# Last stage of a Perceiver layer: ELU of one group over the next, three buffers of split weights, mixed expert order, five expert tiles copied to SBUF

## The chip, the cores and the metric

The kernel runs on one core of one Trainium2 chip. The metric is the device time in microseconds of one execution; for the kernel before, three runs gave 1479.3, 1480.64 and 1482.27 us, median 1480.64. One further execution was profiled.

## The reference

The layer takes 512 tokens `x` of width 512 and 8192 context rows, and adds three parts to `x`, each after a layer norm.

```python
def _layernorm(x, axis=-1, eps=1e-05): ...
# 1: cross attention, 16 heads of 32, softmax over 8192 keys
x = x + xattn(_layernorm(x), ctx, ctx, Wq, bq, Wk, bk, Wv, bv, Wo, bo)
# 2: causal linear attention, token by token
q = jax.nn.elu(x @ Wq + bq) + 1.0
k = jax.nn.elu(x @ Wk + bk) + 1.0
s = s + jnp.einsum('bhd,bhm->bhdm', k_i, v_i)
z = z + k_i
values = jnp.einsum('bhd,bhdm->bhm', q_i, s) / (jnp.einsum('bhd,bhd->bh', q_i, z) + 1e-06)
x = x + (values @ Wo + bo)
# 3: mixture of 8 experts, two per token
logits = jnp.einsum('bsh,eh->bse', tokens, router_w) + router_b
top_p, top_i = jax.lax.top_k(jax.nn.softmax(logits), 2)
w = top_p / (jnp.sum(top_p, axis=-1, keepdims=True) + EPS)
y_all = jnp.einsum('nh,ehd->ned', x, expert_weights)
x = x + (sum over the two chosen experts of w * y)
```

## The kernel before

Three functions follow each other. `project_context` projects the context, `attend` does the cross attention; neither is touched. `finish`, the last 253 us of the profiled execution, does everything behind the softmax: the output projection of the cross attention, the linear attention and the experts. Each engine has its own program there, written out by hand in order, and semaphores tie them together; the order in the code is the order on the engine.

**Products.** Every matmul of full width is done with split numbers: each operand is a high part (`whi`, `xhi`) rounded to the fast format and a low part (`wlo`, `xlo`), and three of the four products are summed (`TERMS`). A tile of 128 tokens by 512 columns takes 4 chunks x 3 terms = 12 matmuls. Weights arrive by DMA in a ring of three raw buffers (`load`, SyncE); ScalarE makes the high part (`split_high`, L1180), GpSimd subtracts it to make the low part (`split_low`, L984). The thirteen weight matrices are numbered in order of use: 0 the output weights of cross attention, 1 to 4 value, query, key and output of the linear attention, 5 to 12 the experts. The split parts live in two buffers each (`w % 2`), so matrix w can be split only when matrix w - 2 has been used.

**Tokens.** They are worked on in four tiles of 128. After an output projection a tile is added to `x4` (`add`), normed on VectorE with one square root on ScalarE (`norm`, `root`), transposed on TensorE (`transpose`, L1017) and split by ScalarE and VectorE (`transposed`, `transposed_low`).

**ELU.** Query and key are projected transposed (L1065), in eight groups, one PSUM bank each: four of the queries, four of the keys. `elu(a) + 1` is exp(min(a, 0)) + relu(a). For each group VectorE clamps (L1335), ScalarE takes exp and relu (L1227, L1228), VectorE adds the two (L1339), and only then clamps the next group. The keys are then transposed back by TensorE (L1071) and copied by ScalarE (L1231).

**Linear attention.** For each token tile c: `causal_scores` (L1083), the mask on VectorE (L1345), `sums` (L1096 and L1100 with the state of the tiles before, L1105 for the new state), division (L1353 on VectorE, L993 on GpSimd).

**Experts.** `expert_tile(n)` computes expert n // 4 on token tile n % 4, for all 32 pairs (L1143); no tokens are gathered. Tile n goes to bank `Y_BANKS[n % 7]`, so seven results can stand in PSUM, and tile n waits from n = 7 on for the sum of tile n - 7 (`y_added`). VectorE multiplies each result by the token's coefficient for that expert and adds it to `x4` (L1442). The coefficients come from the router (L1162, logits transposed at L1170) by a row of small VectorE instructions (L1393 to L1435). Tiles 0 to 2 stand before the router on TensorE, tile 3 between the router and the transposes of the logits.

Of the kernel before, what the change touches and what calls it, by code (L numbers as in the profile page):

```python
# [22 lines left out]
P = 128  # L23
# [814 lines left out]
def finish(nc, ins, out, ident, ones, selectors, o_part, den_d):  # L838
# [9 lines left out]
    RING = 3  # L848
    with ExitStack() as ctx:
# [3 lines left out]
        def sem(name):  # L853
# [3 lines left out]
        whi = sb("w_high", [P, 2, C, D], F32R)  # L857
        wlo = sb("w_low", [P, 2, C, D], F32R)
# [18 lines left out]
        den4 = sb("den4", [P, 4, P])  # L877
        den_sum = sb("den_sum", [P, P])
        den_inv = den4[:, 0, :]
        rden = sb("rden", [P, S])  # L880
# [3 lines left out]
        rows = sb("bias_rows", [1, 3, D])  # L884
# [7 lines left out]
        lgT = sb("logitsT", [E, S])  # L892
# [27 lines left out]
            "a_ps", "a_ready", "lin_ps", "lin_out", "rec_ready", "state_ps", "state_ready"))  # L920
        rt_ps, lgT_ready, logit_ps, negmax, exps, y_ps, y_added, stored = (sem(n) for n in (
# [39 lines left out]
        def _(pool):  # L961
# [19 lines left out]
            def split_low(w):  # L981

                pool.wait_ge(w_hi, w + 1)
                pool.tensor_tensor(wlo[:, w % 2], raw[:, w % RING], whi[:, w % 2].bitcast(F32), ALU.subtract).then_inc(w_lo, 1)  # L984

# [15 lines left out]
        def _(pe):  # L1001
            TERMS = ((0, 0), (0, 1), (1, 0))

            def out_projection(t, b, w, row):

                for c in range(C):
                    for n, (i, j) in enumerate(TERMS):
                        pe.matmul(bank[b][:, :], (ahi, alo)[i][:, c, tokens(t)], (whi, wlo)[j][:, w % 2, c, :],  # L1008
                                  start=c == 0 and n == 0, stop=False)
# [21 lines left out]
            def linear_values(t):  # L1031
# [4 lines left out]
                for c in range(C):  # L1036
                    for n, (i, j) in enumerate(TERMS):
                        pe.matmul(bank[4 + t][:, :], (xhi, xlo)[i][:, c, tokens(t)], (whi, wlo)[j][:, LINEAR_V % 2, c, :],  # L1038
# [18 lines left out]
            for k in range(2):  # L1057
                w = LINEAR_Q + k
                pe.wait_ge(w_lo, w + 1)
                for g in range(C):  # L1060
                    if k:
                        pe.wait_ge(v_ready, g + 1)
                    for c in range(C):
                        for n, (i, j) in enumerate(TERMS):
                            m = pe.matmul(bank[4 * k + g][:, :], (whi, wlo)[j][:, w % 2, c, tokens(g)], (xhi, xlo)[i][:, c, :],  # L1065
# [63 lines left out]
            def expert_tile(n):  # L1129

                e, t = n // C, n % C
                w = EXPERTS + e
                pe.wait_ge(w_lo, w + 1)
                pe.wait_ge(xlo_ready, C + (t if e == 0 else C - 1) + 1)
                if n == 0:
                    pe.wait_ge(lin_out, C)
                elif n == 5:
                    pe.wait_ge(added, 2 * C)
                elif n >= 7:
                    pe.wait_ge(y_added, n - 6)  # L1140
                for c in range(C):
                    for k, (i, j) in enumerate(TERMS):
                        m = pe.matmul(bank[Y_BANKS[n % 7]][:, :], (xhi, xlo)[i][:, c, tokens(t)], (whi, wlo)[j][:, w % 2, c, :],  # L1143
# [11 lines left out]
            expert_tile(2)  # L1155
            transpose(3, 7, 1)
# [8 lines left out]
            for n in range(3, E * C):  # L1165
                expert_tile(n)
                if n == 3:
# [6 lines left out]
        def _(act):  # L1174
            def split_high(w, free=None, count=0):
# [4 lines left out]
                act.activation(whi[:, w % 2], raw[:, w % RING], ACT.Copy).then_inc(w_hi, 1)  # L1180
# [49 lines left out]
            for t in range(C):  # L1230
                act.activation(kk[:, t, :], bank[t][:, :], ACT.Copy).then_inc(kk_ready, 1)  # L1231
            split_high(EXPERTS, qk_ps, 2 * C)
# [25 lines left out]
            root(2, 1)  # L1258
            root(3, 1)
            transposed(2, 2, 1)  # L1260
            transposed(3, 7, 1)
            split_high(EXPERTS + 1, wo_ps, 2 * C)
# [6 lines left out]
            for e in range(2, E):  # L1269
                split_high(EXPERTS + e, y_ps, C * (e - 1))  # L1270

        @block.vector
        def _(dve):
# [56 lines left out]
            for n in range(2 * C):  # L1330
# [4 lines left out]
                dve.tensor_scalar(tmp[:, n % 2, :], bank[n][:, :], cols[:, 1 + k, g:g + 1], 0.0, ALU.add, ALU.min).then_inc(neg_ready, 1)  # L1335
                dve.wait_ge(act_done, n + 1)
# [163 lines left out]
```

## Time and profile before

| | |
|---|---|
| median of three runs | 1480.64 us |
| profiled execution: time, span | 1481.34 us, 1479.6 us |
| TensorE busy in the span | 1413.4 us (96%) |
| VectorE, ScalarE, GpSimd busy | 58%, 48%, 53% |
| mean granted clock of TensorE | 0.982 |
| last function: start to end | about 1227 to 1479.6 us |
| TensorE busy in it (from 1225, sum of fourteen stretches) | 216.6 of 254.6 us |

How to read it: the span goes from the first to the last instruction; the device time has a little around it. The shares are means over three functions with different limits, and the first two fill over four fifths of the span. For the last function the waits, timelines and the chain of waits of its own stretch are what counts. The granted clock is 1.0 at TensorE's higher level (2.4 GHz) and 0.5 at the lower (1.2 GHz).

### The profile page before, as it was taken

To read this page: it belongs to the slowest core of one execution; us is meant where nothing else is said; L and a number is where in the kernel's file an instruction comes from. 1 tells how busy PE (TensorE), PEld (TensorE's weight loads), DVE (VectorE), ACT (ScalarE), POOL (GpSimd) and SP (SyncE) were. 2 spreads that over 40 slices of the span, in tenths; PEclk is the share of its full clock that TensorE was granted. 3 is DMA by queue.
4 is the path that set the end of the run, shared out by engine and by line. 5 is a ranking of instruction groups with operands and counts; after the bars stand their busy time and mean duration, and the time that the engine had idled before them with its cause. 6 is when DMAs were issued, how large, how long until landed. Compare 5 with 4: busy or idle time off the path is not lost. (4 is left out here: it accounts for less than half of the span.)

```text
span 1479.6 us, 20134 instructions
## 1 busy us (share of the span) xinstructions
PE 1413.4 (96%) x7580; PEld 918.9 (62%) x7580; DVE 861.6 (58%) x1356; ACT 711.7 (48%) x1292; POOL 785.1 (53%) x253
## 2 busy tenths in 40 slices
PE   7999999999899999999999999999999995979899
PEld 6678888888664555555555555555555432767677
DVE  5343433433486777787777778777877403455442
ACT  4222222222275666666666667666766673331211
POOL 5000000000087898889889888988988853222332
PEclk9999999999999999999999999999999997989999
DMA  8377576575456765776686677667766534210020
GB/s 274 110 240 226 172 220 197 181 238 179 163 139 162 183 169 154 171 183 174 161 183 169 168 172 185 175 155 172 180 169 156 115 86 147 85 58 1 29 86 29
DMA packets 102069, 230.03 MB, mean 155 GB/s; under 512 B 9889, under 2 KB 42913, under 8 KB 88546
## 3 DMA queue, kind: packets, MB, share of 16 engines
q1 hardware_dynamic: 92914, 162.86, 37.3%
q0 software_dynamic: 9072, 66.06, 20.1%
q8 instruction: 52, 0.85, 0.2%
q14 instruction: 31, 0.25, 0.1%
HBM read 102.14 MB, written 53.61 MB: 105 GB/s over the span
## 5 line engine op out<-in xcount | busy, mean ns | idle before, releaser
L740 DVE TENSOR_REDUCE parts<-pass 128x1 f32<-128x512 f32 x952 | 580.5, 681 | 182.1 <-PE pass L649 180.6
L779 POOL TENSOR_TENSOR pool_sum<-prob,pool_sum 128x2048 f32<-128x2048 f32 x124 | 577.3, 4656 | 30.4 <-ACT prob L811 21.2
L811 ACT ACTIVATE prob<-score 128x512 f32<-128x512 f32 x993 | 502.6, 626 | 122.7 <-PE score L670 122.0
L670 PE MATMUL score<-q,keys 97*128 97x512 f32 x993 | 406.2, 412 | 2.9 <-PEq L86 2.5
L649 PE MATMUL pass<-keys,q 96*128 96x512 f32 x952 | 379.6, 399 | 0.0
L776 POOL TENSOR_TENSOR pool_sum<-prob 128x2048 f32<-128x2048 f32 x16 | 73.0, 4562 | 463.3 <-ACT prob L811 463.3
L670 PEld LDWEIGHTS score<-q,keys 97*128 97x128 f32 x993 | 187.7, 189 | 153.3 <-issue 82.4
L683 PE MATMUL out_ps<-prob,vh 128*32 128x512 f32 x2048 | 244.4, 601 | 3.7 <-ACT prob L811 3.7
L649 PEld LDWEIGHTS pass<-keys,q 96*128 96x128 f32 x952 | 181.9, 191 | 28.7 <-issue 2.7
L251 ACT ACTIVATE khi<-proj,bk_sb 128x512 fp32r<-128x512 f32 x64 | 44.1, 690 | 217.7 <-PE proj L401 217.7
L683 PEld LDWEIGHTS out_ps<-prob,vh 128*32 128x32 f32 x2048 | 55.3, 109 | 125.3 <-issue 95.2
L984 POOL TENSOR_TENSOR w_low<-w_raw,w_high 128x2048 fp32r<-128x2048 f32 x13 | 59.6, 4588 | 113.3 <-ACT w_high L1180 113.3
L316 DVE SCALAR_TENSOR_TENSOR klo<-proj,bk_sb,khi 128x512 fp32r<-128x512 f32 x64 | 47.8, 750 | 118.5 <-ACT khi L251 118.5
L401 PE MATMUL proj<-chi,whi 128*128 128x512 f32 x256 | 101.0, 394 | 6.7 <-DVE clo L299 6.7
L401 PE MATMUL proj<-clo,whi 128*128 128x512 f32 x256 | 101.1, 395 | 0.0
L401 PE MATMUL proj<-chi,wlo 128*128 128x512 f32 x256 | 100.9, 394 | 0.0
L414 PE MATMUL proj<-whi,chi 128*128 128x512 f32 x256 | 100.0, 391 | 0.7 <-ACT o_part L258 0.7
L414 PE MATMUL proj<-whi,clo 128*128 128x512 f32 x256 | 99.8, 390 | 0.0
L414 PE MATMUL proj<-wlo,chi 128*128 128x512 f32 x256 | 99.8, 390 | 0.0
L326 DVE COPY o_part<-proj 128x512 f32<-128x512 f32 x32 | 22.0, 691 | 81.3 <-PE proj L414 81.3
L401 PEld LDWEIGHTS proj<-chi,whi 128*128 128x128 f32 x256 | 48.6, 190 | 17.5 <-DVE clo L299 6.7
L1143 PE MATMUL fin<-w_high,xnT_high 128*128 128x512 f32 x128 | 50.7, 396 | 5.4 <-DVE xnT_low L1295 3.0
(202 smaller groups left out, 1366.8 us busy)
## 6 DMA issues: line engine op xcount, KB each, us to landing
dma_sum<-prob POOLq DMA_DIRECT2D x63, 1024.0 KB, 8.1
keys<-keys_high SPq DMA_DIRECT2D x112, 256.0 KB, 4.7
keys_high<-khi SPq DMA_DIRECT2D x16, 1024.0 KB, 4.4
keys_low<-klo SPq DMA_DIRECT2D x16, 1024.0 KB, 7.8
values<-o_part SPq DMA_DIRECT2D x16, 1024.0 KB, 8.8
vh<-values SPq DMA_DIRECT2D x32, 512.0 KB, 7.6
o_part<-in_ctxT SPq DMA_DIRECT2D x15, 1024.0 KB, 10.9
keys<-keys_low SPq DMA_DIRECT2D x56, 256.0 KB, 4.2
```

The source lines that it names most:

```text
L316: dve.scalar_tensor_tensor(klo[:, u, g, :], bank[g][:, :], bk[:, g:g + 1], khi[:, u, g, :].bitcast(F32), ALU.add, ALU.subtract).then_inc(k ...
L401: m = pe.matmul(bank[g][:, :], w[:, 0, c, g * P:(g + 1) * P], x[:, u, c, :], start=c == 0 and n == 0, stop=c == C - 1 and n == 2)
L414: m = pe.matmul(bank[4 + t % 2][:, :], x[:, u, c, t * P:(t + 1) * P], w[:, 1, c, :], start=c == 0 and n == 0, stop=c == C - 1 and n == 2)
L649: pe.matmul(pass1[n % UNIT_BANKS][:, :], q1[0:KS, u, t * P:(t + 1) * P], keys[0:KS, u, c * 512:(c + 1) * 512], start=True, stop=True).then ...
L670: pe.matmul(score_bank(h, k)[:, :], keys[0:KM, u, k * P:(k + 1) * P], q2[0:KM, u, :], start=True, stop=True).then_inc(score_ready, 1)
L683: m = pe.matmul(out_ps[j * HD:(j + 1) * HD, :], vh[:, 4 * q + j, :], prob[:, (4 * q + j) % SLOTS, :], start=q == 0, stop=q == QUADS - 1)
L740: dve.tensor_reduce(parts[:, n % C, n // C:n // C + 1], pass1[n % UNIT_BANKS][:, :], AX.X, ALU.max).then_inc(part_done, 1)
L776: pool.tensor_tensor(total, four(quads[0]), four(q), ALU.add).then_inc(pool_added, 1)
L779: pool.tensor_tensor(total, four(q), total, ALU.add).then_inc(pool_added, 1)
L811: act.activation(prob[:, k % SLOTS, :], score_bank(h, k)[:, :], ACT.Exp, scale=1.0 / math.sqrt(HD)).then_inc(exp_done, 1)
L984: pool.tensor_tensor(wlo[:, w % 2], raw[:, w % RING], whi[:, w % 2].bitcast(F32), ALU.subtract).then_inc(w_lo, 1)
L1143: m = pe.matmul(bank[Y_BANKS[n % 7]][:, :], (xhi, xlo)[i][:, c, tokens(t)], (whi, wlo)[j][:, w % 2, c, :], start=c == 0 and k == 0, stop=c ...
```

## The change

All of it is in `finish`.

- **Three buffers of split weights.** `whi` and `wlo` get three buffers (`w % RING`). To make room, several small tensors (`den4`, `rden`, `rows`, `lgT`) become parts of `masked`, and `tmp` becomes `rec`. `split_high` of each matrix stands earlier on ScalarE and waits for the matrix three before.
- **ELU.** On VectorE the clamp of group n stands before the sum of group n - 1. The four transposed key tiles are copied by ScalarE (0 and 2) and VectorE (1 and 3).
- **Order of the expert tiles.** `ORDER` lists them: the tiles of expert 1 stand between those of expert 0, from expert 2 on as before. Four tiles, not three, stand before the router; VectorE splits token tile 2 before it norms token tile 3, and ScalarE splits it before the square root for tile 3.
- **Spill.** ScalarE copies the results of the first five tiles (`SPILL`) from PSUM into `up`, `down` and `rec`, which are free by then. VectorE reads those five from SBUF, and TensorE's tiles 7 to 11 wait for these copies instead of for sums.

```diff
+    ORDER = [(0, 0), (0, 1), (1, 0), (0, 2), (1, 1), (0, 3), (1, 2), (1, 3)] + [(e, t) for e in range(2, E) for t in range(C)]
+    SPILL = 5
+    def tiles_until(e, t=None):
+        return max(n for n, (x, y) in enumerate(ORDER) if x == e and t in (None, y)) + 1
...
-        whi = sb("w_high", [P, 2, C, D], F32R)
-        wlo = sb("w_low", [P, 2, C, D], F32R)
+        whi = sb("w_high", [P, RING, C, D], F32R)
+        wlo = sb("w_low", [P, RING, C, D], F32R)
...
-        tmp = sb("tmp", [P, 2, S])
         up = sb("up", [P, 2, S])
         down = sb("down", [P, 2, S])
         rec = sb("rec", [P, 2, S])
+        tmp = rec
...
+        spill = [x[:, j, :] for x in (up, down, rec) for j in range(2)]
...
@@ TensorE
-                        pe.wait_ge(kk_ready, l + 1)
+                        pe.wait_ge((kk_ready, kk_copied)[l % 2], l // 2 + 1)
...
-                e, t = n // C, n % C
+                e, t = ORDER[n]
...
-                pe.wait_ge(xlo_ready, C + (t if e == 0 else C - 1) + 1)
+                pe.wait_ge(xlo_ready, C + t + 1)
                 if n == 0:
                     pe.wait_ge(lin_out, C)
                 elif n == 5:
                     pe.wait_ge(added, 2 * C)
+                elif n >= 7 and n - 7 < SPILL:
+                    pe.wait_ge(y_spilled, n - 6)
                 elif n >= 7:
                     pe.wait_ge(y_added, n - 6)
...
             expert_tile(2)
+            expert_tile(3)
             transpose(3, 7, 1)
...
-            for n in range(3, E * C):
+            for n in range(4, E * C):
                 expert_tile(n)
-                if n == 3:
+                if n == 4:
...
@@ ScalarE
+            split_high(LINEAR_Q)
             values_out(1)
             transposed(3, 3, 0)
-            split_high(LINEAR_Q, wo_ps, C)
+            split_high(LINEAR_K, wo_ps, C)
             values_out(2)
             values_out(3)
+            split_high(LINEAR_O, v_ps, C)
             for n in range(2 * C):
                 k, g = n // C, n % C
-                if g == 0:
-                    split_high(LINEAR_K + k, (v_ps, qk_ps)[k], C)
+                if n == C:
+                    split_high(EXPERTS, qk_ps, C)
...
-            split_high(EXPERTS, qk_ps, 2 * C)
+            split_high(EXPERTS + 1, qk_ps, 2 * C)
...
-            split_high(EXPERTS + 1, wo_ps, 2 * C)
+            def spill_out(n):
+                act.wait_ge(y_ps, n + 1)
+                act.activation(spill[n], bank[Y_BANKS[n]][:, :], ACT.Copy).then_inc(y_spilled, 1)
+            act.wait_ge(pool_vec, C)
+            for n in range(4):
+                spill_out(n)
...
-            for e in range(2, E):
-                split_high(EXPERTS + e, y_ps, C * (e - 1))
+            split_high(EXPERTS + 2, wo_ps, 2 * C)
+            for n in range(4, SPILL):
+                spill_out(n)
+            for e in range(3, E):
+                split_high(EXPERTS + e, y_ps, tiles_until(e - 3))
...
@@ VectorE
+            for n in range(2 * C):
+                negative_part(n)
+                if n:
+                    both_parts(n - 1)
+            both_parts(2 * C - 1)
+            dve.wait_ge(kk_ps, 1)
+            for t in (1, 3):
+                dve.tensor_copy(kk[:, t, :], bank[t][:, :]).then_inc(kk_copied, 1)
...
+            transposed_low(2, 2, 1)
             norm(3, 1)
-            transposed_low(2, 2, 1)
...
+            for n, (e, t) in enumerate(ORDER):
+                if n < SPILL:
+                    dve.wait_ge(y_spilled, n + 1)
+                else:
                     dve.wait_ge(y_ps, n + 1)
...
+                y = spill[n] if n < SPILL else bank[Y_BANKS[n % 7]][:, :]
```

Where the instructions stand now. VectorE, ELU of the first groups (`fin0` to `fin2` are the PSUM banks of groups 0 to 2, `rec` is the new place of `tmp`, the sum writes `o_part`), before:

```order
L1335 TENSOR_SCALAR tmp<-fin0,bias_cols 128x512 [waits qk_ps]
L1339 TENSOR_TENSOR o_part<-o_part,tmp 128x512 [waits elu_parts,act_done]
L1335 TENSOR_SCALAR tmp<-fin1,bias_cols 128x512 [waits qk_ps]
L1339 TENSOR_TENSOR o_part<-o_part,tmp 128x512 [waits elu_parts,act_done]
L1335 TENSOR_SCALAR tmp<-fin2,bias_cols 128x512 [waits qk_ready,qk_ps]
L1339 TENSOR_TENSOR o_part<-o_part,tmp 128x512 [waits elu_parts,act_done]
```

and now:

```order
L1359 TENSOR_SCALAR rec<-fin0,bias_cols 128x512 [waits qk_ps]
L1359 TENSOR_SCALAR rec<-fin1,bias_cols 128x512 [waits qk_ps]
L1366 TENSOR_TENSOR o_part<-o_part,rec 128x512 [waits elu_parts,act_done]
L1359 TENSOR_SCALAR rec<-fin2,bias_cols 128x512 [waits qk_ready,qk_ps]
L1366 TENSOR_TENSOR o_part<-o_part,rec 128x512 [waits elu_parts,act_done]
L1359 TENSOR_SCALAR rec<-fin3,bias_cols 128x512 [waits qk_ready,qk_ps]
```

The clamp of the next group has moved ahead of each sum; the waits are the same.

ScalarE, from the split of the last token tile (`xnT_high` from `fin7`) to the weights behind the exponentials (`pr`), before:

```order
L1188 ACTIVATE xnT_high<-fin7 128x4x128 [waits xT_ps]
L1180 ACTIVATE w_high<-w_raw 128x2048 [waits wo_ps,raw_in0]
L1264 ACTIVATE logitsT<-fin7,router_bias 8x512 [waits rt_ps]
L1267 ACT_TABLE_LOAD
L1267 ACTIVATE pr,small<-fin7,small 128x8 [waits negmax]
L1267 ACTIVATE pr,small<-fin7,small 128x8 x3
L1180 ACTIVATE w_high<-w_raw 128x2048 [waits y_ps,raw_in1]
L1180 ACTIVATE w_high<-w_raw 128x2048 [waits y_ps,raw_in2]
```

and now:

```order
L1200 ACTIVATE xnT_high<-fin7 128x4x128 [waits xT_ps]
L1279 ACTIVATE up<-fin4 128x512 [waits y_ps,pool_chain3]
L1279 ACTIVATE up<-fin5 128x512 [waits y_ps]
L1279 ACTIVATE down<-fin0 128x512 [waits y_ps]
L1279 ACTIVATE down<-fin1 128x512 [waits y_ps]
L1285 ACTIVATE masked<-fin7,router_bias 8x512 [waits rt_ps]
L1288 ACT_TABLE_LOAD
L1288 ACTIVATE pr,small<-fin7,small 128x8 [waits negmax]
L1288 ACTIVATE pr,small<-fin7,small 128x8 x3
L1192 ACTIVATE w_high<-w_raw 128x2048 [waits wo_ps,raw_in1]
L1279 ACTIVATE rec<-fin2 128x512 [waits y_ps]
L1192 ACTIVATE w_high<-w_raw 128x2048 [waits y_ps,raw_in2]
```

Four copies stand where a weight copy (expert 1) stood; the fifth stands behind the high part of expert 2, whose buffer no longer waits for an expert tile, and then the remaining five weight copies follow.

TensorE, first expert tiles; each row is the first matmul of its twelve, `fin2` and `fin7` with `xn3` are the transposes of token tiles 2 and 3. Before:

```order
L1017 MATMUL fin2<-ident,xn3 128x128 [waits xn3_ready]
...
L1143 MATMUL fin0<-w_high,xnT_high 128x512 [waits xlo_ready,w_lo]
...
L1017 MATMUL fin7<-ident,xn3 128x128 [waits xn3_ready]
...
L1162 MATMUL fin7<-xnT_high,router_high 8x512 [waits xlo_ready,router_lo]
```

and now:

```order
L1026 MATMUL fin2<-ident,xn3 128x128 [waits xn3_ready]
...
L1154 MATMUL fin0<-w_high,xnT_high 128x512 [waits xlo_ready,w_lo]
...
L1154 MATMUL fin1<-w_high,xnT_high 128x512 [waits xlo_ready,w_lo]
...
L1026 MATMUL fin7<-ident,xn3 128x128 [waits xn3_ready]
...
L1174 MATMUL fin7<-xnT_high,router_high 8x512 [waits xlo_ready,router_lo]
```

A second expert tile (bank `fin1`) stands between the two transposes now. The first of the two is of expert 1 and token tile 0.

## Rows read from the trace of the kernel before

**Rows 1.** What TensorE waited for, 1225 to 1480 us: total, times, longest.

```profile
PE fin L1071 <- DVE o_part L1339: 5.7, 3, 2.0
...
PE fin L1143 <- DVE xnT_low L1295: 3.0, 1, 3.0
...
PE fin L1143 <- DVE res L1442: 2.4, 1, 2.4
```

**Rows 2.** Timeline, TensorE at the ELU: start, us, engine, line, what, idle before.

```profile
1282.73 0.47 PE L1065 MATMUL fin<-xnT_high,w_high 128*128 128x512 f32 x1 [0.66 <-POOL w_low L984]
...
1304.59 0.60 PE L1071 MATMUL fin<-ident,o_part 128*128 128x128 f32 x4
...
1312.23 1.11 PE L1071 MATMUL fin<-ident,o_part 128*128 128x128 f32 x4 [2.04 <-DVE o_part L1339]
1314.03 5.13 PE L1083 MATMUL fin<-o_part 32*128 32x128 f32 x32 [0.69 <-ACT o_part L1231]
```

**Rows 3.** Timeline, VectorE's part of the ELU.

```profile
1285.74 0.75 DVE L1335 TENSOR_SCALAR tmp<-fin,bias_cols 128x512 f32<-128x512 f32 x1 [8.88 <-PE fin L1065]
...
1306.70 0.74 DVE L1335 TENSOR_SCALAR tmp<-fin,bias_cols 128x512 f32<-128x512 f32 x1
1308.79 0.69 DVE L1339 TENSOR_TENSOR o_part<-o_part,tmp 128x512 f32<-128x512 f32 x1 [1.34 <-ACT o_part L1228]
```

**Rows 4.** Chain of waits, linear attention: start, us, what.

```profile
1319.94 3.64 PE fin L1096 x64
1323.59 2.49 PE fin L1105 x16
...
1331.11 0.57 PE fin L1096 x16
...
1334.76 1.79 PE fin L1105 x16
1336.55 2.19 PE fin L1083 x24
```

**Rows 5.** One stretch: us, busy us of each engine, granted clock, DMA.

```profile
1311.00:1325.00 14.00, 11.30 (x108) 9.99 (x109) 3.46 (x5) 5.32 (x8) 4.53 (x1) 0.51 0.15 35
```

**Rows 6.** Timelines of GpSimd and VectorE, where both work.

```profile
897.48 4.89 POOL L779 TENSOR_TENSOR pool_sum<-prob,pool_sum 128x2048 f32<-128x2048 f32 x1
...
902.52 4.59 POOL L779 TENSOR_TENSOR pool_sum<-prob,pool_sum 128x2048 f32<-128x2048 f32 x1
...
1298.93 4.61 POOL L984 TENSOR_TENSOR w_low<-w_raw,w_high 128x2048 fp32r<-128x2048 f32 x1 [9.73 <-ACT w_high L1180]
...
1300.05 4.04 DVE L1339 TENSOR_TENSOR o_part<-o_part,tmp 128x512 f32<-128x512 f32 x1 [1.54 <-ACT o_part L1228]
...
1400.63 4.60 POOL L984 TENSOR_TENSOR w_low<-w_raw,w_high 128x2048 fp32r<-128x2048 f32 x1 [3.61 <-ACT w_high L1180]
...
1401.01 4.25 DVE L1419 TENSOR_TENSOR small<-top,small 128x8 f32<-128x8 f32 x1
...
1405.97 0.16 DVE L1426 TENSOR_TENSOR small<-small 128x4 f32<-128x4 f32 x1
...
1407.25 5.36 DVE L1442 SCALAR_TENSOR_TENSOR res<-fin,coef,res 128x512 f32<-128x512 f32 x8
```

**Rows 7.** Chain of waits to the end; TensorE's and ScalarE's timeline (first, last).

```profile
1381.17 0.65 PE L1017 MATMUL fin<-ident,xn 128*128 128x128 f32 x4
...
1384.87 4.47 PE fin L1143 x12
...
1391.40 2.92 PE fin L1162 x12
...
1397.04 0.35 PE fin L1170 x4
...
1408.15 68.28 PE fin L1143 x300
...
1411.23 1.92 ACT L1180 ACTIVATE w_high<-w_raw 128x2048 fp32r<-128x2048 f32 x1 [10.68 <-PE fin L1143]
```

More of the change, by code:

```diff
@@ L873, in finish @@
         rec = sb("rec", [P, 2, S])
+        tmp = rec
         sel32, spread = selectors
-        den4 = sb("den4", [P, 4, P])
+        spill = [x[:, j, :] for x in (up, down, rec) for j in range(2)]
+        den4 = masked[:, 1, 1, :].rearrange("p (j n) -> p j n", j=4)
         den_sum = sb("den_sum", [P, P])
         den_inv = den4[:, 0, :]
-        rden = sb("rden", [P, S])
+        rden = masked[:, 1, 0, :]
         mask = sb("mask", [P, 4, P])
@@ L883, in finish @@
         cols = sb("bias_cols", [P, 3, C])
-        rows = sb("bias_rows", [1, 3, D])
+        rows = masked[0:1, 0, 0:3, :]
         BR = HD + 1
@@ L891, in finish @@
         rbias = sb("router_bias", [E, 1])
-        lgT = sb("logitsT", [E, S])
+        lgT = masked[0:E, 0, 3, :]
         iota = sb("iota", [P, E])
@@ L920, in finish @@
             "a_ps", "a_ready", "lin_ps", "lin_out", "rec_ready", "state_ps", "state_ready"))
+        y_spilled, kk_copied = sem("y_spilled"), sem("kk_copied")
         rt_ps, lgT_ready, logit_ps, negmax, exps, y_ps, y_added, stored = (sem(n) for n in (
@@ L1179, in split_high @@
                     act.wait_ge(free, count)
-                act.activation(whi[:, w % 2], raw[:, w % RING], ACT.Copy).then_inc(w_hi, 1)
+                act.activation(whi[:, w % RING], raw[:, w % RING], ACT.Copy).then_inc(w_hi, 1)
             def root(t, n):
@@ L1229, in _ @@
             act.wait_ge(kk_ps, 1)
-            for t in range(C):
+            for t in (0, 2):
                 act.activation(kk[:, t, :], bank[t][:, :], ACT.Copy).then_inc(kk_ready, 1)
-            split_high(EXPERTS, qk_ps, 2 * C)
+            split_high(EXPERTS + 1, qk_ps, 2 * C)
             def sums_out(c):
@@ L1329, in _, with negative_part @@
             transposed_low(3, 3, 0)
-            for n in range(2 * C):
+            def negative_part(n):
                 k, g = n // C, n % C
@@ L1335, in _, with both_parts @@
                 dve.tensor_scalar(tmp[:, n % 2, :], bank[n][:, :], cols[:, 1 + k, g:g + 1], 0.0, ALU.add, ALU.min).then_inc(neg_ready, 1)
+            def both_parts(n):
+                k, g = n // C, n % C
                 dve.wait_ge(act_done, n + 1)
@@ L1435, in _ @@
             link(dve.tensor_tensor(coef[:, :, :], coef[:, :, :], coef2[:, :, :], ALU.add))
-            n = 0
-            for e in range(E):
-                for t in range(C):
+            for n, (e, t) in enumerate(ORDER):
+                if n < SPILL:
+                    dve.wait_ge(y_spilled, n + 1)
+                else:
                     dve.wait_ge(y_ps, n + 1)
-                    if e:
-                        dve.wait_ge(y_added, n - C + 1)
-                    dve.scalar_tensor_tensor(x4[:, t, :], bank[Y_BANKS[n % 7]][:, :], coef[:, t, e:e + 1], x4[:, t, :],
-                                             ALU.mult, ALU.add).then_inc(y_added, 1)
-                    n += 1
+                if e:
+                    dve.wait_ge(y_added, tiles_until(e - 1, t))
+                y = spill[n] if n < SPILL else bank[Y_BANKS[n % 7]][:, :]
+                dve.scalar_tensor_tensor(x4[:, t, :], y, coef[:, t, e:e + 1], x4[:, t, :],
+                                         ALU.mult, ALU.add).then_inc(y_added, 1)
 def perceiver(nc, ins, out):
```

12 lines of the change are left out of this document (6 added, 6 removed).

## The prediction

> **What bounds the kernel now.** I first looked up which part of the program is touched: only the last function, which in this execution runs from about 1227 us to the end at 1479.6. Then I read what TensorE waits for there. In this stage it is the engine that everything returns to, and three of its waits lie where the code changes: 5.7 us in three pieces for the ELU sums, 3.0 us for the third token tile's low half, 2.4 us for the first expert sum [rows 1]. Next comes TensorE's own timeline around the ELU [rows 2]: the eight groups of the query and key projections run without a pause from 1282.73 to 1304.59, which is 2.73 us a group. After that TensorE does four small transposes spread over 8 us, the last at 1312.23, and can start the causal scores only at 1314.03. The reader is to see that the projections were long done and that VectorE and ScalarE, passing one group back and forth, set that time: one group takes 1306.70 to 1309.48 [rows 3], 2.8 us, as long as TensorE needs for it, and everything that is late once stays late. After that, in the chain of waits, the work behind the gap goes slowly [rows 4], and the granted clock says why: 0.51 in 1311 to 1325, nearly all of it the lower of the two levels, 1.2 GHz [rows 5]. Last I read the end of the chain [rows 7]: from 1408.15 on nothing but 25 expert tiles back to back, 68.28 us. So the end moves by whatever TensorE is spared before and within the experts.
>
> **ELU.** Of each group, the clamp (L1335) and the sum (L1339) are VectorE's, exp and relu ScalarE's. The change lets VectorE clamp group n+1 before it sums group n. A group then costs VectorE 0.74 + 0.69 = 1.43 us and ScalarE some 1.2 us (between L1335 and L1339 stand 1.35 us [rows 3]), both under TensorE's 2.73. So the ELU follows the projections, and what counts is the last group. The projections start 0.7 us earlier: the 0.66 us of idle before L1065 [rows 2] were for the low half of Wq, which with three split buffers is made while TensorE still works on the values. That gives 1282.05 + 21.86 = 1303.9 for their end. The clamp starts 0.28 us after a group's end (1285.74 less 1282.73 and 2.73 [rows 3]), and from a clamp's start to the end of its sum it is 2.8 us (the sum starts 2.09 later and takes 0.69). So the last transposes start at 1307.0 instead of 1312.23: **5.2 us**. ScalarE's larger split copy between groups 3 and 4 (1.9 us) lies in the slack of 1.5 us a group plus the clamp's lead; it costs nothing, and without that slack it would cost under 1 us. The first weight copies moved forward on ScalarE lie beside value tiles that TensorE works on for 2.7 us each; the third token tile's high half comes some 0.5 us later, and nothing needs it sooner. The key copies shared by ScalarE and VectorE gain nothing, since the first of them alone was waited for.
>
> **The clock behind it.** The same work costs, at the two levels: causal scores 5.13 against 2.92 (2.19 for three of the four heads), sums 3.64 against 2.28 (4 x 0.57), state 2.49 against 1.79, last transposes 1.11 against 0.60 [rows 2, 4]: together 4.8 us. The gap before it shrinks from 8 us to 3, with the transposes in it, but the causal scores, which fill only 32 rows, follow. I take 2.8 of the 4.8, because the long half-clock stretch should get shorter rather than vanish; the ends are 0 and 4.8.
>
> **Router and first expert tiles.** On the clock of the trace of before, all stages ahead shifted as one: the transposes of token tile 2 start at 1381.17. Before, TensorE then waited for that tile (3.0 us) and did one expert tile at the lower clock in part, 4.47 us instead of 2.73. Now two tiles stand there; the first, of expert 1 and token tile 0, needs nothing new but expert 1's low half. GpSimd makes that straight after its last attention piece at about 1376, done by about 1380.7, 1.1 us before it is needed. The second needs token tile 2, whose low half VectorE now makes before the norm of tile 3. So 1381.8 + 2 x 2.73 = 1387.25; then the 2.06 us of transposes and wait as before (1389.34 to 1391.40), and the router's 2.92: done at 1392.25 instead of 1394.32, with one tile more behind it. What is left is 28 tiles and 0.35 of logit transposes, 76.8 us, so the last tile would end at 1469.05 instead of 1476.43: **7.4 us**, if TensorE never waits. The five copies on ScalarE (some 0.6 us each) lie under the wait for the router and behind the exponentials; without that cover the four in front of the logits would put 2.4 us into the coefficient chain. What follows the last tile (0.75 and the store) stays.
>
> **The new wait.** With five tiles spilled, TensorE gets through tile 11 without a sum. Tile 12 needs the sixth sum; TensorE is there at 1395.33 + 7 x 2.73 = 1414.4. Are six sums done by then? The coefficient chain on VectorE starts 2.06 us earlier, and before it ended 1407.22 after one held instruction: L1419 took 4.25 us for 8 elements while GpSimd's 4.60 us subtraction ran, and ended 0.03 after it; L1339 took 4.04 likewise [rows 6]. Before, GpSimd had nothing queued after that subtraction: the next high half waited for expert tiles, until 1411.23 [rows 7]. Now its buffer is free as soon as tile 5 ends (1398.1) and the one after it at 1403.5, so three subtractions stand back to back on GpSimd: 1398.57, 1403.3, 1408.1, the last ending at 1412.8. Between two such instructions only 0.15 us pass (902.37 to 902.52 [rows 6]). Each VectorE instruction of the kind that was held gets in at the seam, one or two of 0.2 us at a time: L1419 and L1421 at the first, two more at the second, and from L1426 on (1405.97 to 1407.22, 1.25 us) everything at the third. Coefficients at 1413.9 instead of 1405.2; five sums out of SBUF and one out of PSUM at 0.67 each (5.36 / 8 [rows 6]), so the sixth at 1418.0. TensorE waits 3.6 us. A pause of 3.0 us was followed by the lower clock, which cost a tile 1.7 us, the one of 2.4 was not [rows 7]; I add 1.2. Cost: **4.8 us**. No run of before shows a queue of subtractions against this chain, so the bounds are wide: 0 if the chain runs through after its first release, and 10.6 if the fifth sum meets a fourth subtraction, which begins at about 1416.8 (3.6 + 4.6, and 2.4 of clock).
>
> Here the Trainium skill has a rule that speaks against the change (SBUF — State Buffer, "Who interferes with whom"): a VectorE instruction with two SBUF inputs contends with a GpSimd instruction that reads SBUF, and who starts first keeps the shared port for its whole length. By it the first five sums, which read PSUM before and now read SBUF twice, can be held as well. The trace agrees for L1339 and L1419 (4.04 and 4.25 us under one subtraction). By the rule the 10.6 is possible; without it the cost would be 0.
>
> **Sum.** Profiled execution 1481.34 (span 1479.6 and 1.74 around it): 1481.34 - 5.2 - 2.8 - 7.4 + 4.8 = 1470.7. It lies 0.7 above the median of the three runs, 1480.64, so for a median **1470.0 us**.
>
> **Rivals.**
> A, the forecast, 1470.0: chance 0.45.
> B, the chain is held once, as before: coefficients at 1405.2, six sums by 1409.3, no wait at tile 12, 1470.0 - 4.8 = 1465.2. For it: before, eleven instructions ran in 1.96 us right after the release. Against it: nothing was queued on GpSimd then. 0.22.
> C, the fifth sum (or the whole chain) also meets the fourth subtraction: 1470.0 + 5.8 = 1475.8. For it: that subtraction starts within 0.2 us of the fifth sum by my times. 0.20.
> D, the ELU does not overlap as it says: two of the sums are held (before, one for 4.04 us) so that the clamp behind them comes late at the end, 4 us of the gain gone, 1474.0. Against it: the subtraction now lies at 1297 to 1302, two groups before the end. 0.08.
> E, slower than before: after the pause at tile 12 TensorE stays at its lower level. By the ratio of the causal scores at the two levels (5.13 to 2.92 [rows 2, 4]) a tile of 2.73 then costs 2.1 us more; the 15.4 - 3.6 = 11.8 us that are left are used up from the sixth such tile on, and ten of them give 1480.6 - 11.8 + 21 = 1490. For it: the half-clock stretch before lasted over 13 us. Against it: that was small matmuls, and the expert tile after the 3.0 us pause was back at full pace within its 4.47 us [rows 7]. 0.05.
>
> **Range and chances.** About 0.2% (3 us) is what a measurement of this kernel tells from no change, so faster means below 1477.7. A, B and D are below it, and most of C: faster 0.91, same 0.05, slower 0.04. The range runs from below B, with the clock's 4.8 got back whole or in part, to above C: 1463.0 to 1477.0. The likeliest case's own range is 1467 to 1473 (2 us of clock either way, 1 of pause).
>
> **What would show it.** ELU: the last transposes of the keys some 3 us after the last projection, and no wait of TensorE over 1.5 us among them. Clock: the stretch at 0.5 after them under 7 us. Router: TensorE without a pause between the transposes of token tile 2 and those of tile 3. Tail: one pause before the thirteenth expert tile, 3 to 4 us, and on VectorE three instructions of over 3.5 us among the coefficient chain, each ending with a subtraction on GpSimd. I am wrong in the main if that pause is missing (B), is over 7 us (C), or if the causal scores still start over 6 us after the projections.

## The result and the profile after

Six runs of the changed kernel took 1471.3 to 1473.1 us, median 1472.63; the kernel before, on the same chip, 1478.8 to 1483.1, median 1481.03. The ratio is 0.9942 with a 95% interval of 0.9929 to 0.9955: 8.4 us less, where 10.6 were forecast (1470.0). The profiled execution took 1471.46 us (span 1469.7), 9.9 less than the profiled one of before; 2.0 of these lie ahead of the first output projection of the last function (1249.78 against 1251.80), in code whose work is the same. That leaves 7.9 us to explain. Below, times of after are put on the clock of before by adding 2.02.

What TensorE waited for in the last function of the changed kernel: total, times, longest. Lines are those of the changed file: L1080 is the transposes of the keys, L1154 the expert tiles, L1480 the expert sums, L1026 the token transposes, L1174 the router.

```profile
PE fin L1154 <- DVE res L1480: 3.6, 1, 3.6
...
PE fin L1026 <- DVE xn L1314: 2.1, 1, 2.1
...
PE fin L1174 <- DVE xnT_low L1319: 1.5, 1, 1.5
PE fin L1080 <- DVE o_part L1366: 1.3, 2, 0.8
```

Against [rows 1]: the 5.7 us for the ELU sums are down to 1.3, the 3.0 us for the third token tile are gone, and the wait for the expert sums has grown from 2.4 to 3.6. The one before the transposes of a token tile has grown to 2.1 from the 0.6 of the kernel before:

```profile
PE fin L1017 <- DVE xn L1290: 0.6, 1, 0.6
```

The chain of waits of the changed kernel, from the key and query projections to the causal scores of the second token tile:

```profile
1280.03 22.01 PE fin L1074 x96
...
1304.91 0.67 PE fin L1080 x4
...
1306.25 1.17 PE fin L1092 x11
...
1309.98 3.64 PE fin L1105 x64
1313.62 2.98 PE fin L1114 x16
1316.60 1.10 PE fin L1092 x11
```

The last transposes start 2.9 us after the projections end, on the clock of before at 1306.9 instead of 1312.23 [rows 2]. The first sums take 3.64 us as before [rows 4], at the lower clock; the scores of the second tile start at 1318.6 on that clock instead of 1326.07, where the chain of before has them (its state ended at 1323.59 + 2.49, [rows 4]).

Now the tail. VectorE in the coefficient chain, GpSimd's subtractions and TensorE's chain from the same execution:

```profile
1390.78 0.18 DVE L1453 RECIPROCAL small<-small 128x4 f32<-128x4 f32 x1
1390.99 4.27 DVE L1455 TENSOR_TENSOR small<-top,small 128x8 f32<-128x8 f32 x1
1395.30 4.53 DVE L1457 TENSOR_TENSOR small<-small 128x4 f32<-128x4 f32 x1
1399.86 4.54 DVE L1458 TENSOR_SCALAR small<-small 128x4 f32<-128x4 f32 x1
1404.44 0.17 DVE L1459 TENSOR_SCALAR small<-small 128x4 f32<-128x4 f32 x1
...
1406.01 1.41 DVE L1480 SCALAR_TENSOR_TENSOR res<-up,coef,res 128x512 f32<-128x512 f32 x2
...
1409.32 4.70 DVE L1480 SCALAR_TENSOR_TENSOR res<-fin,coef,res 128x512 f32<-128x512 f32 x7
...
1390.61 13.77 POOL L993 TENSOR_TENSOR w_low<-w_raw,w_high 128x2048 fp32r<-128x2048 f32 x3 [19.69 <-ACT w_high L1192]
1408.72 5.12 POOL L993 TENSOR_TENSOR w_low<-w_raw,w_high 128x2048 fp32r<-128x2048 f32 x1 [4.34 <-ACT w_high L1192]
...
1384.27 2.74 PE fin L1154 x12
...
1410.22 56.31 PE fin L1154 x240
```

Three small instructions of VectorE take 4.27, 4.53 and 4.54 us, for 8, 4 and 4 elements a partition; three subtractions on GpSimd fill 1390.61 to 1404.38. The reciprocal ahead of them (L1453) ran in 0.18 under the same subtraction. Below, a VectorE instruction that takes 3 us or more over its own work and ends with a subtraction is called held, and the moment between two subtractions that stand back to back a seam. The coefficients are ready at 1405.97, the sixth sum ends at 1410.1, and tile 12 starts at 1410.22: TensorE has waited 3.58 us, and the 20 tiles behind take 56.31 us, not 54.6 [rows 7: 68.28 / 25 = 2.73 each].

### The profile page after: what moved, and what is told of

It reads as the page before. It is cut to its first block and busy times, and to the rows that moved or that the text cites. A ratio compares the mean times of both kernels' runs of the same rounds, so it can differ in the third digit from the quotient of the medians.

```text
span 1469.7 us, 20139 instructions
## 1 busy us (share of the span) xinstructions
PE 1406.8 (96%) x7580; PEld 915.3 (62%) x7580; DVE 872.7 (59%) x1358; ACT 712.2 (48%) x1295; POOL 785.9 (53%) x253
## 5 line engine op out<-in xcount | busy, mean ns | idle before, releaser
L401 PEld LDWEIGHTS proj<-chi,wlo 128*128 128x128 f32 x256 | 48.7, 190 | 11.0
```

The costliest lines, as they stand in the source:

```text
L401: m = pe.matmul(bank[g][:, :], w[:, 0, c, g * P:(g + 1) * P], x[:, u, c, :], start=c == 0 and n == 0, stop=c == C - 1 and n == 2)
```

## The experiments

Behind the first timing of the changed kernel stand twelve runs of eleven kernels in three groups, each beside runs of the kernel before on the same chip. From group to group the median of before moved from 1481.0 to 1483.4, so across groups ratios are compared rather than times.

| kernel | median us | ratio to before, 95% interval | last function, us |
|---|---|---|---|
| changed, first timing | 1472.63 | 0.9942 (0.9929 to 0.9955) | 219.9 |
| changed, third group | 1473.31 | 0.9936 (0.9911 to 0.9960) | 219.9 |
| GpSimd waits for five sums | 1465.21 | 0.9893 (0.9874 to 0.9913) | 214.5 |
| the same, third group | 1466.07 | 0.9887 (0.9864 to 0.9910) | 215.4 |
| one subtraction made twice | 1481.76 | 1.0012 (0.9997 to 1.0027) | 228.0 |
| sums read PSUM only | 1479.76 | 0.9985 (0.9971 to 0.9999) | 227.7 |
| old expert order | 1469.03 | 0.9925 (0.9901 to 0.9949) | 215.7 |
| GpSimd waits, old expert order | 1469.54 | 0.9910 (0.9886 to 0.9935) | 216.1 |
| early low half, no spill | 1469.69 | 0.9913 (0.9889 to 0.9936) | 214.3 |
| before, ELU order alone | 1477.71 | 0.9956 (0.9940 to 0.9972) | 221.9 |
| changed, ELU in turn | 1478.57 | 0.9984 (0.9968 to 1.0000) | 224.2 |
| changed, matmuls in the 2.1 us pause | 1472.75 | 0.9936 (0.9915 to 0.9957) | 220.7 |
| GpSimd waits, matmuls in the pause | 1468.91 | 0.9898 (0.9874 to 0.9922) | 214.0 |

Since what stands ahead of the touched function moves by up to some 5 us from execution to execution, a second measure helps: in each profiled execution the time from the first output projection of the last function (first row of L1008, or of its line in the other files) to the end of the span. The last column has it, and "the last function takes" means it below. It is 227.8 us before and 219.9 after, and 219.9 again in the second execution of the changed kernel that was profiled. It is one number of one execution, and the clock's stretches fall differently in each: in nine of these traces the code up to the output projection of the third token tile is that of the changed kernel; in seven of them that projection took 4.34 or 4.35 us, in two (old expert order; early low half, no spill) 2.76 and 2.77. So 1.6 us of this measure can differ without any edit.

### GpSimd waits

```diff
             for w in range(EXPERTS + 1, WEIGHTS):
+                if w == EXPERTS + 3:
+                    pool.wait_ge(y_added, 5)
                 split_low(w)
```

> The changed kernel, and GpSimd waits for the first five sums before it makes the low half of expert 3 (the second of the three subtractions that stand back to back). Theory (the coefficient chain is held once per queued subtraction, and TensorE's 3.6 us pause before tile 12 is its sixth sum): only one VectorE instruction of over 4 us is left in the chain, coefficients some 9 us earlier, no pause before tile 12 and no low clock behind it: 1472.6 - 3.6 - 1.7 = 1467.3 us. Rival (the pause comes from the sums themselves or from ScalarE's copies): the pause stays, 1472.6 or more. Rival (the low halves come too late then): a pause of 2 to 5 us before tile 12 or 16.

It and the changed kernel were run once more beside each other in the third group, with these expectations:

> The changed kernel with GpSimd's wait for five sums before expert 3's low half, once more. Theory: no pause before tile 12, 5.3 to 7.4 us under the changed kernel of this group, near 1466 us.

> The changed kernel once more, beside the three others of this group, to have the same chip for the comparison. All theories: 1472.6 us, one pause of 3.6 us before tile 12.

Measured: 1465.21 us, and 1466.07 in the third group, where the changed kernel had 1473.31. VectorE's chain, GpSimd and TensorE's chain of that kernel:

```profile
1392.20 4.27 DVE L1457 TENSOR_TENSOR small<-top,small 128x8 f32<-128x8 f32 x1
1396.50 0.16 DVE L1459 TENSOR_TENSOR small<-small 128x4 f32<-128x4 f32 x1
...
1398.47 1.41 DVE L1482 SCALAR_TENSOR_TENSOR res<-up,coef,res 128x512 f32<-128x512 f32 x2
...
1391.82 4.63 POOL L993 TENSOR_TENSOR w_low<-w_raw,w_high 128x2048 fp32r<-128x2048 f32 x1 [19.70 <-ACT w_high L1194]
1401.96 13.76 POOL L993 TENSOR_TENSOR w_low<-w_raw,w_high 128x2048 fp32r<-128x2048 f32 x3 [5.51 <-DVE res L1482]
...
1388.56 73.70 PE fin L1156 x324
```

One held instruction is left, its follower takes 0.16, and TensorE runs its last 27 tiles in 73.70 us without a pause. From the first output projection to the end it is 214.5 us (215.4 in the second execution profiled) against 219.9: 4.5 to 5.4 less, as the theory had it (5.3). The medians fall by more, 7.4 and 7.2; the traces of the touched function show no place for the rest. The low halves made later were late for no tile: the waits of TensorE show none for them.

### One subtraction more

```diff
+                if w == EXPERTS + 3:
+                    pool.wait_ge(w_hi, w + 1)
+                    pool.tensor_tensor(wlo[:, w % RING], raw[:, w % RING], whi[:, w % RING].bitcast(F32), ALU.subtract).then_inc(w_twice, 1)
+                    pool.wait_ge(w_twice, 1)
                 split_low(w)
```

(`w_twice` is a new semaphore, declared with the others.)

> The changed kernel, with the subtraction for expert 3 made twice, so that one more stands in GpSimd's queue while the coefficients are computed. Theory (one VectorE instruction passes at each seam between two subtractions): the queue now reaches until the fourth next subtraction is ready as well, so two more instructions are held, the sixth sum comes some 8.8 us later, 1481.4 us. Weaker form (only the one added subtraction counts): 4.6 us later, 1477.2. Rival (the held time has a cause other than the queue): 1472.6.

Measured: 1481.76 us, the whole gain of the change undone by one instruction of 4.6 us on GpSimd, for which TensorE's waits show nothing here. TensorE's wait, and VectorE's timeline:

```profile
PE fin L1158 <- DVE res L1484: 12.0, 1, 12.0
...
1390.36 4.26 DVE L1459 TENSOR_TENSOR small<-top,small 128x8 f32<-128x8 f32 x1
1394.65 4.54 DVE L1461 TENSOR_TENSOR small<-small 128x4 f32<-128x4 f32 x1
1399.23 0.17 DVE L1462 TENSOR_SCALAR small<-small 128x4 f32<-128x4 f32 x1
1399.44 4.45 DVE L1463 TENSOR_SCALAR small<-small 128x4 f32<-128x4 f32 x1
...
1404.00 4.39 DVE L1466 TENSOR_TENSOR small<-small 128x4 f32<-128x4 f32 x1
1408.42 4.42 DVE L1467 TENSOR_TENSOR small<-small 128x8 f32<-128x8 f32 x1
```

Five held instructions instead of three, and a pause of 12.0 us instead of 3.6: the strong form of the theory, 8.4 where 8.8 were expected. At the seam at 1399.2 the held L1461 ends and L1462 runs whole, before L1463 is held by the next subtraction. So a seam lets one or two through.

### Sums out of PSUM

```diff
-    SPILL = 5
+    SPILL = 0
```

Four of the five copies still run here; nothing reads them.

> The changed kernel without the five copies to SBUF: all sums read PSUM, tile 7 waits for the first sum. Theory: TensorE would be at tile 7 11 us after the router but the chain is held by two subtractions (the third waits for tile 7 itself), so it pauses 6.7 us there instead of 3.6 before tile 12, in all 4.0 us more than the changed kernel: 1476.6 us. Rival (the copies buy nothing): 1472.6. Rival (the copies hide the whole chain, 11 us): 1483.

Measured: 1479.76 us. TensorE's wait and VectorE's chain:

```profile
PE fin L1154 <- DVE res L1480: 9.3, 1, 9.3
...
1395.97 4.21 DVE L1455 TENSOR_TENSOR small<-top,small 128x8 f32<-128x8 f32 x1
1400.22 4.41 DVE L1457 TENSOR_TENSOR small<-small 128x4 f32<-128x4 f32 x1
1404.66 0.17 DVE L1458 TENSOR_SCALAR small<-small 128x4 f32<-128x4 f32 x1
...
1395.59 9.02 POOL L993 TENSOR_TENSOR w_low<-w_raw,w_high 128x2048 fp32r<-128x2048 f32 x2 [19.67 <-ACT w_high L1192]
```

The chain is held twice, as expected, since the third subtraction waits for a tile that TensorE has not done. The pause of 9.3 us is 2.6 longer than expected: I had counted three tiles between the logits and tile 7, where two stand (tiles 5 and 6), an error of 2.73. With that the theory's number is 9.4. So the spill is worth 9.3 - 3.6 = 5.7 us of pause while GpSimd holds the chain up; the medians say 7.1.

### The old expert order

```diff
-    ORDER = [(0, 0), (0, 1), (1, 0), (0, 2), (1, 1), (0, 3), (1, 2), (1, 3)] + [(e, t) for e in range(2, E) for t in range(C)]
+    ORDER = [(e, t) for e in range(E) for t in range(C)]
...
             expert_tile(2)
-            expert_tile(3)
             transpose(3, 7, 1)
...
-            for n in range(4, E * C):
+            for n in range(3, E * C):
                 expert_tile(n)
-                if n == 4:
+                if n == 3:
...
-            for n in range(4):
+            for n in range(3):
                 spill_out(n)
...
-            for n in range(4, SPILL):
+            for n in range(3, SPILL):
```

> The changed kernel with the expert tiles in the order of before (expert 0 first, three tiles ahead of the router), spill and buffers as changed. Theory (the end hangs on the sixth sum, not on TensorE's order): TensorE does 1.5 us of pause more before the router, but the router and with it the chain come 1.2 us earlier, and the pause before tile 12 shrinks from 3.6 to about 1: 1471.4 us or, if the clock then stays high, 1470. Rival (the mixed order is worth what it saves TensorE, 1.5 to 4 us): 1474 to 1476.

Measured: 1469.03 us, 3.6 under the changed kernel by medians, more than expected. TensorE's wait for the sums and the held instructions:

```profile
PE fin L1154 <- DVE res L1479: 0.8, 1, 0.8
...
1391.45 4.26 DVE L1454 TENSOR_TENSOR small<-top,small 128x8 f32<-128x8 f32 x1
1395.75 4.53 DVE L1456 TENSOR_TENSOR small<-small 128x4 f32<-128x4 f32 x1
...
1401.20 4.58 DVE L1465 TENSOR_TENSOR coef<-iota,topf 128x32 f32<-128x32 f32 x2
```

Three are held again, the third (L1465) by a subtraction that came 0.8 us after the two before it. Counted from the first output projection the chain starts 2.6 us sooner than in the changed kernel, and the pause is 0.8 us. TensorE's 20 last tiles took 54.68 us, without a low clock. Not all of this comes from the order: 1.6 of the 2.6 us, and of the 4.2 us by which the last function is shorter (215.7 against 219.9), are the output projection of the third token tile, 2.76 instead of 4.35 us in this execution, which the edit does not touch. What is left still fits the theory: the mixed order, taken alone, bought nothing while the sixth sum set the end. It was tried once more with the chain free:

> GpSimd's wait for five sums and the expert order of before together. Without the wait, the old order made the changed kernel faster, since the router and the chain come earlier and the end hung on the chain. Theory: with the chain free, TensorE's own pauses count again, the 1.5 us before the third tile returns and nothing is won elsewhere: 1.5 us over the kernel with the wait alone, near 1467.5. Rival (the old order is simply better): 1 to 3 us under it, near 1464.

Measured: 1469.54 against 1466.07 of the same group with the new order, 3.5 more, where 1.5 was expected. The 1.5 us pause before the third tile is back in the waits:

```profile
PE fin L1156 <- DVE xnT_low L1320: 1.5, 1, 1.5
```

From the first output projection to the end it is 216.1 us against 214.5 and 215.4. The direction is as expected, 0.7 to 1.6 us by this measure, but the intervals of the two ratios overlap, and the size beyond 1.5 us is not settled.

### Nothing on GpSimd during the chain, and no spill

```diff
-    SPILL = 5
+    SPILL = 0
...
+                if w == EXPERTS + 3:
+                    pool.wait_ge(y_added, 1)
                 split_low(w)
...
             root(3, 1)
+            split_high(EXPERTS + 2, wo_ps, 2 * C)
             transposed(3, 7, 1)
...
-            for n in range(4):
+            for n in range(min(4, SPILL)):
                 spill_out(n)
...
-            split_high(EXPERTS + 2, wo_ps, 2 * C)
```

> The changed kernel without copies to SBUF, but expert 2's parts are made before the router instead of during the coefficient chain, and GpSimd waits for the first sum before expert 3's low half. So no subtraction runs during the chain. Theory (the spill only covers a chain that GpSimd holds up): no VectorE instruction of over 1 us in the chain, first sum some 6.7 us after the logits, TensorE at tile 7 after 5.5 us, pause 1.2 us, 1.2 over the kernel with the wait alone: near 1467. Rival (the copies are needed in any case): a pause of 4 us or more, 1470 or more.

Measured: 1469.69 us, 3.6 over the kernel with the wait alone instead of 1.2. The trace shows what the theory said: no held instruction, a pause of 1.0 us.

```profile
PE fin L1156 <- DVE res L1482: 1.0, 1, 1.0
...
1393.51 0.17 DVE L1457 TENSOR_TENSOR small<-top,small 128x8 f32<-128x8 f32 x1
...
1395.68 5.36 DVE L1482 SCALAR_TENSOR_TENSOR res<-fin,coef,res 128x512 f32<-128x512 f32 x8
...
1396.58 68.28 PE fin L1156 x300
```

From the first output projection to the end it is 214.3 us in this execution, no more than with the wait alone (214.5, 215.4). But here the output projection of the third token tile took 2.77 us, and 4.34 and 4.35 in those two. With 4.35 it would be 215.9, 0.5 to 1.4 us over them, which fits the 1.2 expected; the rest of the 3.6 by the medians has no place in the trace. What the run does settle is the mechanism: with nothing on GpSimd, the chain from the logits' maximum to the first sum takes 5.77 us. With one, two, three and five held instructions it took 9.84 (before, 1397.41 to 1407.25) and 9.87 (GpSimd waits), 14.06, 18.62 (after) and 27.0: 4.1 to 4.3 us for each.

### The ELU order, alone and taken back

Alone in the kernel before, and put back in the changed kernel; the first of the two edits is

```diff
...
+            for n in range(2 * C):
+                negative_part(n)
+                if n:
+                    both_parts(n - 1)
+            both_parts(2 * C - 1)
```

and the second calls `both_parts(n)` right behind `negative_part(n)`.

> The kernel before, with only VectorE's order in the ELU changed (the next group's clamp ahead of the sum). Theory: the ELU then follows the projections without the third buffer too; the last transposes come 2.8 us plus 0.3 after the projections' end at 1304.6, so 4.6 us earlier than before, and about 2 us of the low clock behind them go: 1481.0 - 6.6 = 1474.4 us. Rival (the order alone does nothing, the third buffer is what frees the stage): 1481.0. Rival (the low clock is not touched): 1476.4.

> The changed kernel with only VectorE's order in the ELU put back. Theory: the ELU's own pace of 2.7 us a group and the holds under GpSimd's subtractions return, 5.3 us, with about 2 us of low clock: 1479.9 us. Rival (the earlier start of the projections keeps part of it): 1479.2. Rival (the ELU was never what TensorE waited for): 1472.6.

Measured: alone 1477.71 us against 1482.72 of before in its group, 5.0 less by the medians and 6.5 by the ratio of 0.9956 (0.44% of 1482.7). Taken back 1478.57 us, a ratio of 0.9984 where the changed kernel has 0.9942, a difference of 0.42% or 6.2 us. That is near the 6.6 and 7.3 expected, a little under. In the traces the last function is 5.9 us shorter with the new order alone (221.9 against 227.8) and 4.3 longer with it taken back (224.2 against 219.9); in the latter the clock fell favourably in two places, 1.6 us each (2.77 us for the output projection, 54.70 for the 20 last tiles). TensorE's waits for the sums in the two kernels:

```profile
PE fin L1071 <- DVE o_part L1342: 1.3, 2, 0.8
```

```profile
PE fin L1080 <- DVE o_part L1366: 5.5, 4, 2.0
...
PE fin L1154 <- DVE res L1478: 3.6, 1, 3.6
```

1.3 us with the new order, 5.5 with the old, whatever the buffers. With the order taken back, the pause in the tail is 3.6 again, so the tail does not depend on the ELU's order. What the third buffer is worth by itself was not run.

### Matmuls in the pause

```diff
             pe.wait_ge(a_ready, 4 * C)
+            for n in range(8):
+                pe.matmul(bank[3][:, :], ahi[:, 0, tokens(0)], whi[:, LINEAR_O % RING, 0, :], start=True, stop=True)
             transpose(1, 1, 1)
```

> The changed kernel with eight added matmuls of full width (0.23 us each, into a bank that is free, result not used) in TensorE's 2.1 us pause before the transposes of token tile 1. Theory (the low clock on the output projection behind it, 1.6 us, comes from that pause): the projection stays at 2.75 us and the time falls by up to 1.6, to 1471.0 us. Rival (the low clock comes from the small matmuls ahead, whatever stands in the pause): 1472.6, or a little more where the added matmuls are late.

Measured: 1472.75 us, no gain to be seen. The output projection behind the pause in the changed kernel and here, and here the last 20 tiles:

```profile
1359.74 4.35 PE fin L1017 x12
```

```profile
1362.34 2.74 PE fin L1017 x12
...
1411.19 57.55 PE fin L1154 x240
```

Locally the theory holds: 4.35 us in the changed kernel, 2.74 now, the low clock is gone from that place. But the tail took 57.55 us instead of 56.31 with the same pause of 3.6 ahead, and the last function took 220.7 us against 219.9. Both edits together:

> Both edits together: GpSimd waits for five sums before expert 3's low half, and eight matmuls fill the 2.1 us pause. Theory: the two gains add, 1467.3 - 1.6 = 1465.7 us. Rival (a low stretch that is avoided in one place comes in another): 1467.3.

Measured: 1468.91 (0.9898 against 0.9893 and 0.9887 without the matmuls): no gain by the timings; the last function took 214.0 us against 214.5 and 215.4. In this execution the low clock stood in the sums ahead of the pause. One execution each does not say whether a stretch that is filled always comes back elsewhere. Neither timing shows a gain, but the intervals reach some 3 us to each side, so a gain of 1.6 us is not excluded.

## Why the prediction was right, and which step missed

- **ELU, 5.2 us**: 5.3 measured (1312.23 against 1304.91 + 2.02). The projections started at 1282.0 on the clock of before, as worked out. Two sums took longer under subtractions, 1.48 us in the first group and 2.98 two groups before the end, and cost nothing at the end. Both single edits confirm it.
- **Clock behind the ELU, 2.8 us**: 2.15 (the second tile's scores 7.45 us earlier, less 5.3). The half-clock stretch got shorter, from the 0.51 of [rows 5] to

```profile
1302.00:1316.00 14.00, 11.14 (x126) 9.53 (x125) 6.15 (x10) 5.55 (x8) 0.00 (x0) 0.76 0.18 69
```

  in granted clock (the column behind GpSimd's busy time), but the first sums (3.64 us) were still in it. The causal scores ahead of them were not:

```profile
1306.25 2.91 PE L1092 MATMUL fin<-o_part 32*128 32x128 f32 x32 [0.69 <-ACT o_part L1245]
```

  which is 2.91 us against 5.13 before [rows 2].
- **Router and first tiles, 2.06 us sooner**: 1384.27 + 2.02 = 1386.29 against 1394.32, and by the transposes of tile 2 (1381.17 against 1373.26 + 2.02 = 1375.28) it was 5.9 us ahead before and 8.0 behind: 2.1. Two tiles in 5.48 us, as worked out.
- **The step that missed: all stages ahead shifted as one.** The third tile's 4.47 us [rows 7] did come down to 2.73. But the forecast carried the output projection before it over unchanged, and in the changed kernel this took 4.35 instead of 2.77 us: 1.6 lost. From the last mask to the normed token tile VectorE's chain (reciprocal, norm) takes 7.87 us in both kernels (1360.72 to 1368.59, and 1351.24 to 1359.11), and TensorE does the last sums meanwhile. Four matmuls of these sums before, and the same four after:

```profile
1362.13 1.22 PE L1100 MATMUL fin<-o_part,state 128*128 128x128 f32 x4
```

```profile
1352.66 0.71 PE L1109 MATMUL fin<-o_part,state 128*128 128x128 f32 x4
```

  Before, the lower clock fell on these sums, where VectorE's chain hid it. In the changed kernel they ran at the higher clock, TensorE waited 2.1 us instead of 0.6, and the lower clock came on the projection behind the pause, where nothing hides it. With matmuls in that pause the projection took 2.74 us; the 1.6 did not show in the time. The edit does not settle where the clock falls: in two of nine traces with the same code up to there (old expert order; early low half, no spill) it fell on the sums again (here the old expert order), and the projection took 2.76 and 2.77 us.

```profile
1357.61 1.22 PE L1109 MATMUL fin<-o_part,state 128*128 128x128 f32 x4
```

  What decides it, no run shows. Seven of the nine traces have it on the projection, so the forecast lacked a term of 1.6 us here, but one that does not come in every execution.
- **The new wait, 3.6 us, and 1.2 for the clock**: 3.58, and 1.7 (56.31 - 54.6; 56.30 in the second execution). Here too the clock's part is not sure to come: with the ELU in turn, the pause was 3.6 us and the 20 tiles behind it took 54.70. Three held instructions, each ending with a subtraction. In the detail I was off: I had two coming through at the first seam and two at the second, and one came through at each. Since the third subtraction's end decides, that made little difference: 1.6 us of chain were left behind it instead of 1.25. The Trainium skill's rule (SBUF — State Buffer, "Who interferes with whom", that the later one is blocked for the other's whole length) is what the trace shows here too, in both directions: GpSimd's subtraction at 1408.72 took 5.12 us, not 4.6, and began under a sum out of SBUF (L1480 at 1408.66, 0.75), in one instance.
- **Rivals**: B (held once) is excluded by the three rows and by the kernel with GpSimd's wait, which is that case made real; C (the fifth sum held by a fourth subtraction) was missed by 0.06 us: the subtraction came, at 1408.72, but the fifth sum had begun at 1408.66, and the kernel with one more subtraction shows what it costs; D and E did not occur (TensorE was back at the higher clock well before the end: 56.31 us for 20 tiles).

Sum by what was measured: 5.3 + 2.15 - 1.6 + 2.1 - 0.15 (behind the router: 82.11 before, 82.26 after, instead of the 81.6 of the forecast) = 7.8 us in the touched function, against 10.6. Of the 2.8 missing, 1.6 are the moved low clock, 0.65 the shorter gain behind the ELU, 0.65 the dearer tail, less 0.1 more from the ELU.

## What to carry to other kernels

When a chain of many small VectorE instructions out of SBUF decides something, look at what GpSimd has queued in that time, not only at how busy it is: each queued long instruction can hold one link of the chain for its whole length, and freeing buffers earlier makes the queue longer. A wait on GpSimd that puts its work behind the chain made no tile wait here and was worth 4.5 to 5.4 us in the traces and 7 in the timings. Where a pause of TensorE is removed, ask which engine's chain the next one hangs on, and count a low-clock stretch as moved until a run shows that it is gone.

## What the runs showed of the hardware

- A VectorE instruction on 4 elements with an immediate scalar (L1458, one input) is held as a two-input one is: 4.54 us. The reciprocal (L1453, 0.18) and the sums out of PSUM are not. A held norm of 512 elements (L1314, at 1366.85 in the changed kernel) took 4.35 us, where an undisturbed one took 0.55; nothing needed it sooner.
- With a second GpSimd instruction waiting, the held VectorE instruction still gets in at the seam, and the next GpSimd instruction mostly gets in ahead of the next of VectorE (once, with the subtraction made twice, one more of VectorE came first). GpSimd is not slowed by it: three subtractions in 13.77 us, 4.59 each, as fast as alone (4.60 [rows 6]).
- How long a pause was did not by itself tell which level followed. In the changed kernel the first sums ran at the lower clock (3.64 us) though the scores ahead of them ran at the higher (2.91 us) and no pause from 1306 to 1310 was over 0.82 us. A projection ran at the lower clock behind a pause of 2.1 us; the pause of 2.4 us before the experts in the kernel before was followed by full clock. Behind a pause of 3.6 us before tile 12 the 20 tiles took 56.31 and 56.30 us in two executions of the changed kernel, and 54.70 with the ELU in turn.
